# A macaron block of three stages on eight cores: how the second tile of the first FFN is transposed, which load comes first, and where residual rows live

## The edit

TensorE now transposes position 1 as well, after the whole of the first R, into four PSUM banks that ScalarE and VectorE copy into xT. The first R is six groups interleaved over the chunks and two groups after them. GpSimd's queue loads w_fr ahead of the rows of position 1. The rows of position 2 are loaded once w_fr is in. In all FFN positions the first group of K and of R waits for the mixed chunks one by one, and the first group of V for the squared chunks. VectorE's order in position 16 becomes: prepare 17, prepare 18, mix K of 17, then gates with the R mixing between them; before, 18 was prepared after the K mixing. ScalarE begins its mixing of 17 after the fifth tanh instead of after the eighth. The fourth residual block of position 0, and that of position 23, have a buffer of their own (xp0), so neither waits for a store. The homes of x in later positions shift by some buffers. The arithmetic is the same.

```diff
@@ -191,8 +201,10 @@
         for b in range(4):
             if n == 0:
                 home = (xr[b][:], d_xr[b]) if b < NXR else xp_s[0]
+            elif n == 1:
+                home = xs_s[b]
             elif n <= NT:
-                home = (xs_s[0:4] + xp_s)[(4 * (n - 1) + b) % 7]
+                home = (xp_s[1:] + xs_s[0:4] + xp_s[:1])[(4 * (n - 2) + b) % 7]
             elif n <= 2 * NT:
                 home = xp_s[(4 * (n - 1) + b) % NXP]
             else:
...
@@ -206,6 +218,18 @@
         x, loaded, value, _ = x_home[n, b]
         return (x, d_x1[b], 16) if n == 1 else (x, loaded, value)
 
+    def residual(p, b):
+        q = xr_no(p, b)
+        if (p, b) == (0, 3):
+            return xp[0][:], d_xp[0], 16
+        if (p, b) == (NPOS - 1, 3):
+            return xp[0][:], d_xp[0], 16 * (sum(h[1] is d_xp[0] for h in x_home.values()) + 1)
+        return xr[q % NXR][:], d_xr[q % NXR], 16 * (q // NXR + 1)
+    def xt_landed(e, n):
+        e.wait_ge(d_xT, 64 * (n - 1))
     def rows(p, b):
         k = p % NT
         return slice(k * TT + b * 128, k * TT + (b + 1) * 128)
...
@@ -217,16 +241,18 @@
         return (Y1, Y2, Y)[p // NT]
 
 
-    def pe_first_transposes(t):
-        psb = [banks.take(t, ("T", 0, k))[:].bitcast(BF16) for k in range(4)]
-        for b in range(4):
-            t.wait_ge(v_norm, b + 1)
-            for cc in range(8):
-                k, c = divmod(cc, 2)
-                op = t.transpose(out=psb[k][:, c * 512 + b * 128:c * 512 + (b + 1) * 128],
-                                 in_=xn[:, b, cc * 128:(cc + 1) * 128], identity=idb[:])
-                if b == 3 and c == 1:
-                    banks.done(op, ("T", 0, k))
+    def pe_transposes(t, n):
+        ks = range(4)
+        psb = {k: banks.take(t, ("T", n, k))[:].bitcast(BF16) for k in ks}
+        for b in range(4):
+            t.wait_ge(v_norm, 4 * n + b + 1)
+            for k in ks:
+                for c in range(2):
+                    cc = 2 * k + c
+                    op = t.transpose(out=psb[k][:, c * 512 + b * 128:c * 512 + (b + 1) * 128],
+                                     in_=xn[:, b, cc * 128:(cc + 1) * 128], identity=idb[:])
+                if b == 3:
+                    banks.done(op, ("T", n, k))
 
     def pe_first_k(t):
         ps = [banks.take(t, ("K", 0, jc)) for jc in range(8)]
...
@@ -241,33 +267,38 @@
                     banks.done(op, ("K", 0, jc))
 
     def pe_first_r(t):
-        ps = {}
+        ps = [banks.take(t, ("R", 0, g)) for g in range(6)]
         for cc in range(8):
             t.wait_ge(v_mix, 8 + cc + 1)
             if cc % 2 == 0:
                 t.wait_ge(d_w0["w_fr"][cc // 2], 16)
-            for g in range(8):
+            for g in range(6):
                 b, h = divmod(g, 2)
-                if cc == 0:
-                    ps[g] = banks.take(t, ("R", 0, g))
                 op = t.matmul(out=ps[g][:], lhsT=xrT[:, cc, b * 128:(b + 1) * 128],
                               rhs=wf1["r"][:, cc, h * 512:(h + 1) * 512], start=(cc == 0), stop=(cc == 7))
                 if cc == 7:
                     banks.done(op, ("R", 0, g))
...
+    def pe_wx(t, key, w, jc, act, act_half=0, mixed=None):
         ps = banks.take(t, key)
         for cc in range(8):
             if act_half and cc == 4:
                 t.wait_ge(act_xa, act_half)
+            if mixed is not None:
+                t.wait_ge(v_mix, mixed + cc + 1)
             op = t.matmul(out=ps[:], lhsT=w[:, cc, jc * 128:(jc + 1) * 128], rhs=act[:, cc, :],
                           start=(cc == 0), stop=(cc == 7))
         banks.done(op, key)
 
-    def pe_xw(t, key, w, g, act):
+    def pe_xw(t, key, w, g, act, made=None, n=0):
         ps = banks.take(t, key)
         b, h = divmod(g, 2)
         for cc in range(8):
+            if made is not None:
+                t.wait_ge(made, n + cc + 1)
             op = t.matmul(out=ps[:], lhsT=act[:, cc, b * 128:(b + 1) * 128],
                           rhs=w[:, cc, h * 512:(h + 1) * 512], start=(cc == 0), stop=(cc == 7))
         banks.done(op, key)
...
@@ -275,25 +306,25 @@
     def pe_k(t, p):
         if p == NT * 2:
             t.wait_ge(d_w2["w_fk"], 16)
-        t.wait_ge(v_mix, 16 * ffn_no(p) + 8)
         for jc in range(8):
-            pe_wx(t, ("K", p, jc), (wf1 if p < NT else wf2)["k"], jc, xkT)
+            pe_wx(t, ("K", p, jc), (wf1 if p < NT else wf2)["k"], jc, xkT,
+                  mixed=None if jc else 16 * ffn_no(p))
 
     def pe_r(t, p):
         if p == NT * 2:
             t.wait_ge(d_w2["w_fr"], 16)
-        t.wait_ge(v_mix, 16 * ffn_no(p) + 16)
         for g in range(8):
-            pe_xw(t, ("R", p, g), (wf1 if p < NT else wf2)["r"], g, xrT)
+            pe_xw(t, ("R", p, g), (wf1 if p < NT else wf2)["r"], g, xrT,
+                  None if g else v_mix, 16 * ffn_no(p) + 8)
 
     def pe_v(t, p):
         if p == 0:
             t.wait_ge(d_w["w_fv"], 16)
         if p == NT * 2:
             t.wait_ge(d_w2["w_fv"], 16)
-        t.wait_ge(act_ka, 8 * ffn_no(p) + 8)
         for g in range(8):
-            pe_xw(t, ("V", p, g), (wf1 if p < NT else wf2)["v"], g, ka1 if p == 1 else kaT)
+            pe_xw(t, ("V", p, g), (wf1 if p < NT else wf2)["v"], g, ka1 if p == 1 else kaT,
+                  None if g else act_ka, 8 * ffn_no(p))
 
     def pe_attn(t, p):
...
@@ -395,57 +428,71 @@
                      transpose=True).then_inc(d_xT, 16)
 
     def store(sy, p, b):
-        q = 4 * p + b
         if is_attn(p):
             banks.evacuated(sy, ("AV", p, b, 1))
         else:
             sy.wait_ge(vy.sem, 4 * ffn_no(p) + b + 1)
-        sy.dma_start(out=target(p)[rows(p, b), :], in_=xr[q % NXR][:]).then_inc(d_st[q % NXR], 16)
-    def last_store(sy):
+        sy.dma_start(out=target(p)[rows(p, b), :], in_=residual(p, b)[0]
+                     ).then_inc(d_s0 if (p, b) == (0, 3) else d_st[xr_no(p, b) % NXR], 16)
+    def load_last(sy):
         p, b = NPOS - 1, 3
-        x = xr[(4 * p + b) % NXR]
+        prior = max(k for k in x_home if x_home[k][1] is d_xp[0])
+        sy.wait_ge(v_norm, 4 * prior[0] + prior[1] + 1)
+        sy.dma_start(out=residual(p, b)[0], in_=source(p)[rows(p, b), :]).then_inc(d_xp[0], 16)
...
+    def sync_first(sy):
+        sy.wait_ge(d_w0["w_fr"][3], 16)
+        for b in range(4):
+            load_x(sy, 2, b)
+        for b in range(4):
+            transpose_block(sy, 2, b)
+        for b in range(4):
+            store(sy, 0, b)
+        for b in range(4):
+            load_x(sy, 3, b)
     def sync_ffn(sy, p):
...
@@ -510,9 +558,9 @@
         g.wait_ge(d_xr[1], 16)
         load_w_pieces(g, "w_fk", wf1["k"])
         pool_rstd(g, 0, 1, 4)
+        load_w_pieces(g, "w_fr", wf1["r"])
         for b in range(4):
             g.dma_start(out=x_block(1, b)[0], in_=X[rows(1, b), :]).then_inc(d_x1[b], 16)
-        load_w_pieces(g, "w_fr", wf1["r"])
         load_w(g, "w_fv", wf1["v"], d_w["w_fv"])
         g.dma_start(out=brep[:], in_=BVR).then_inc(d_brep, 16)
         for n in range(1, NPOS):
...
-    def act_first_xt(s, k):
-        ps = banks.wait(s, ("T", 0, k))
-        if k == 0:
-            s.wait_ge(v_carry, 1)
+    def act_xt(s, n, k):
+        ps = banks.wait(s, ("T", n, k))
+        s.wait_ge(v_carry, n + 1)
         op = s.copy(out=xT[:, 2 * k:2 * k + 2, X0:X0 + TT],
                     in_=ps[:].bitcast(BF16).rearrange("p (c t) -> p c t", c=2))
-        banks.release(op, ("T", 0, k))
+        banks.release(op, ("T", n, k))
 
     def act_mix(s, n, i):
         m = 16 * ffn_no(n) + i
         cc = i % 8
         om = omk if i < 8 else omr
-        if n == 0:
-            banks.evacuated(s, ("T", 0, cc // 2))
+        if n < 2:
+            banks.evacuated(s, ("T", n, cc // 2))
...
@@ -592,28 +639,34 @@
         banks.release(op, ("R", p, g))
 
     def act_first_two(s):
+        act_xt(s, 0, 0)
+        act_mix(s, 0, 0)
+        act_mix(s, 0, 1)
+        act_xt(s, 0, 2)
+        for i in range(2, 16):
+            act_mix(s, 0, i)
         act_first_ka(s)
-        for i in range(8):
-            act_mix(s, 1, i)
         for g in range(8):
             act_tanh(s, 0, g)
-        for i in range(8, 16):
+        act_xt(s, 1, 0)
+        act_xt(s, 1, 2)
+        for i in range(16):
             act_mix(s, 1, i)
         act_ka_of(s, 1)
 
     def act_ffn(s, p):
         n = p + 1
         mixes = n < NPOS and not is_attn(n)
-        early = mixes and prepared_at(n) < p
+        first = 2 if n < NPOS and prepared_at(n) < p else 4
         if p > 1:
             act_ka_of(s, p)
         for g in range(8):
             act_tanh(s, p, g)
-            if early and 2 <= g < 6:
-                act_mix(s, n, 2 * (g - 2))
-                act_mix(s, n, 2 * (g - 2) + 1)
+            if mixes and first <= g < first + 4:
+                act_mix(s, n, 2 * (g - first))
+                act_mix(s, n, 2 * (g - first) + 1)
         if mixes:
-            for i in range(8 if early else 0, 16):
```

(179 more changed lines are left out.)

22 lines of the change are left out of this document (10 added, 12 removed).

## The computation

```python
def layernorm(x): ...                       # over the last axis, eps 1e-5
def ffn(x):                                 # x (B, T, 1024); W_k, W_r, W_v are 1024 x 1024
    x_prev = shift(x, 1)                    # the row before, zero for the first
    r = sigmoid((mu_r * x + (1 - mu_r) * x_prev) @ W_r.T)
    k = (mu_k * x + (1 - mu_k) * x_prev) @ W_k.T
    return r * (square(relu(k)) @ W_v.T)
def attn(x):
    xn = layernorm(x, g, b)
    q, k, v = split(xn @ qkv_w + qkv_b)
    k = elu(k * sigmoid(xn @ gate_w + gate_b)) + 1
    q = elu(q) + 1
    a = tril(q @ k.T)
    return (a @ v) / (sum(q * cumsum(k)) + 1e-6)
x = x + 0.5 * ffn(layernorm(x))             # x (16, 2048, 1024) float32
x = x + attn(x)
x = x + 0.5 * ffn(layernorm(x))
```

## Where the time went without the edit

| what | value |
|---|---|
| time, median of 3 runs | 1408.17 us (1406.45 to 1450.51) |
| profiled execution: its own time | 1407.29 us |
| its span, slowest core (core 6) | 1405.7 us (cores 1400.0 to 1405.7) |
| granted TensorE clock, mean of a core | 0.989 to 0.993 |
| PE (TensorE matmul) busy | 1355.4 us, 96% |
| DVE / ACT / POOL busy | 851.7 / 603.5 / 118.6 us |
| share of PE in the chain that ended last | 88% |
| PE waiting in the whole span, the largest | 17.9 us at L263 for DVE L729, once; 16.0 us at L226 for xn (4 times); 4.6 us at L263 for the gate L744, once; 3.2 us at L238; 1.5 us at L271 |
| granted clock, 48 to 55 / 55 to 65 / 65 to 72 / 72 to 80 us | 1.00 / 0.67 / 0.50 / 0.79 |

### One profiled run, no edit

How to read it: one execution, slowest core, us unless ns; L and a number is a source line. 1 busy time by engine, 2 the same in 40 slices (tenths; PEclk the granted TensorE clock), 3 DMA queues, 4 the chain that set the end, 5 groups by cost and what they waited for, 6 DMA issues and landing times.

```text
span 1405.7 us, 20929 instructions; the slowest of 8 cores (1400.0 to 1405.7 us)
## 1 busy us (share of the span) xinstructions
PE 1355.4 (96%) x6608; PEld 642.7 (46%) x6608; DVE 851.7 (61%) x1468; ACT 603.5 (43%) x980; POOL 118.6 (8%) x222
## 2 busy tenths in 40 slices
PE   4599999999999999999999999999999899999998
PEld 2244444444444454454554445454454344444443
DVE  6377866776376846447137674725634886667553
ACT  4354666656341414224214232422334465665552
POOL 3111111110010100001001010100101110110000
PEclk9899999999999999999999999999999999999999
DMA  8977888765524233140140605023498275565532
GB/s 189 188 166 233 231 217 225 191 209 135 143 103 115 96 106 93 44 165 16 31 165 16 195 23 179 25 50 146 88 167 284 80 224 184 173 195 150 150 120 75
DMA packets 141899, 196.23 MB, mean 140 GB/s; under 512 B 102496, under 2 KB 102496, under 8 KB 140256
## 3 DMA queue, kind: packets, MB, share of 16 engines
q1 hardware_dynamic: 138192, 171.57, 40.2%
q0 software_dynamic: 3600, 23.33, 9.6%
HBM read 141.65 MB, written 50.33 MB: 137 GB/s over the span
## 4 chain that ended last, share of the span: by engine, by line
PE 88%; DVE 4%; SPq 3%; DMA 2%; ACT 2%; issue 1%; POOL 0%; DVEq 0%; ACTq 0%; POOLq 0%
PE ps L263 37%; PE ps L271 34%; PE ps L342 8%; PE ps L324 8%; SPq L394 3%; DVE bst L682 2%; DVE RC L729 1%; ACT RC L556 1%; DMA xr<-x 1%; DMA xT<-xn 1%; ACT xT L563 0%; DMA xr<-y2s 0%; POOL rstd L489 0%; DMA y1s<-xr 0%; ACT RC L591 0%
## 5 line engine op out<-in xcount | busy, mean ns | idle before, releaser
L263 PE MATMUL ps<-xT,RA 128*128 128x512 bf16 x1536 | 333.1, 379 | 0.8 <-ACT xT L563 0.8
L729 DVE SCALAR_TENSOR_TENSOR RC<-xT,cols_s,RC 128x512 bf16<-128x512 bf16 x256 | 185.1, 747 | 127.1 <-ACT RC L556 127.1
L556 ACT ACTIVATE RC<-xT,cder 128x512 f32<-128x512 bf16 x256 | 175.8, 718 | 160.9 <-DVE RC L729 141.3
L263 PEld LDWEIGHTS ps<-xT,RA 128*128 128x128 bf16 x1536 | 149.9, 98 | 182.0 <-issue 2.3
L744 DVE SCALAR_TENSOR_TENSOR RB<-RC,ps 128x512 f32<-128x512 f32 x128 | 87.3, 685 | 84.7 <-PE ps L271 72.0
L631 ACT ACTIVATE RC<-ps,cder 128x512 f32<-128x512 f32 x64 | 43.9, 687 | 213.4 <-PE ps L263 213.4
L486 POOL TENSOR_SCALAR vare<-mv 128x1 f32<-128x1 f32 x96 | 31.4, 328 | 1088.7 <-DVE mv L684 1088.7
L342 PE MATMUL ps<-RB,RC 128*128 128x342 bf16 (+2 forms) x796 | 121.3, 312 | 0.0
L263 PE MATMUL ps<-RC,RA 128*128 128x512 bf16 x512 | 114.6, 385 | 4.6 <-DVE RB L744 4.6
L324 PE MATMUL ps<-RC,RB 128*128 128x512 bf16 (+3 forms) x640 | 119.0, 347 | 0.0
L263 PE MATMUL ps<-RC,RB 128*128 128x512 bf16 x448 | 99.3, 383 | 17.9 <-DVE RC L729 17.9
(11 more groups left out here) (78 smaller groups left out, 1274.0 us busy)
## 6 DMA issues: line engine op xcount, KB each, us to landing
xr<-x SPq DMA_DIRECT2D x32, 512.0 KB, 6.4
y1s<-xr SPq DMA_DIRECT2D x32, 512.0 KB, 3.3
xr<-y1s SPq DMA_DIRECT2D x32, 512.0 KB, 6.0
y2s<-xr SPq DMA_DIRECT2D x32, 512.0 KB, 3.2
xr<-y2s SPq DMA_DIRECT2D x32, 512.0 KB, 5.4
y<-xr SPq DMA_DIRECT2D x31, 512.0 KB, 3.0
xp<-y1s SPq DMA_DIRECT2D x28, 512.0 KB, 7.7
xp<-y2s SPq DMA_DIRECT2D x16, 512.0 KB, 7.8
```

Of the source, the lines that this page charges most:

```text
L263: op = t.matmul(out=ps[:], lhsT=w[:, cc, jc * 128:(jc + 1) * 128], rhs=act[:, cc, :], start=(cc == 0), stop=(cc == 7))
L556: s.activation(out=u32[:, m % 2, :], in_=xT[:, cc, X0 - 1:X0 - 1 + TT], func=AF.Identity, scale=om[:, cc:cc + 1]).then_inc(act_u, 1)
L729: v.scalar_tensor_tensor(out=dst[:, cc, :], in0=xT[:, cc, X0:X0 + TT], scalar=mu[:, cc:cc + 1], in1=u32[:, m % 2, :], op0=ALU.mult, op1=AL ...
```

## Timing with the edit

Run time went down by 0.86%.

The changed kernel takes 1396 us: its runs on record are 1393.58, 1395.68 and 1396.26 us, against 1406.45 and 1408.17 us before. The ratio is 0.9914, 95% interval 0.9885 to 0.9943, so 12.1 us (0.86% of 1408) are won: faster, by less than 2%. (Runs in which the chip slowed some cores, 1484 us here and 1451 and 1626 us of the kernel before, are left out of every comparison, and where a profiled run is one of them only its other cores are read.) The profiled execution took 1396.26 us; its slowest core, now core 7, has a span of 1394.6 us, the others 1387.7 to 1392.2 us.

The account below looks back on a forecast made before the run. TensorE was taken to bound the kernel, so its idle or slowed time won moves the end one for one: 7 + 1.5 + 7 + 0.7, about 16 us, less about 1 for new waits. Predicted 1392 us, range 1386 to 1400.

Parts of the forecast that it names:

- the second FFN: Position 16: preparing 18 during the DMA transposes and mixing from the fifth tanh start gates about 10 us earlier; 7 us back.
- the tail: End of the kernel: the last residual's wait goes, giving some 0.7 us.
- the gap of the opening: Behind the first R: with TensorE transposing, K of position 1 ends near 80.5 instead of 87.7 us; 7 us won.
- The transposes: Opening, on TensorE: 4 x 1.0 us of transposes plus 1.9 us of copies, putting the first mixing near 60 us.
- The first R: Opening: the first R ends at 54.6 us, the start of the 17.9 us wait before K of position 1.
- The low clock in K of position 1: K of position 1: about 1.5 us goes to the low clock that the gap leaves.
- V of position 1: The residual block that waited for a reload gets its own buffer, taking away the 1.5 us wait there.
- The rival, late rows of position 1: Opening: rows queue behind w_fr and land only near 60 us; with position 16's tanh stalled, 1409 us; no separate chance given.

## Looking back

### Why the prediction was partly wrong

The forecast was 1392 us in a range of 1386 to 1400, a gain of about 16 us. The time, 1396 us, lies in the range, but the gain is 12.1 us: one step was wrong in sign and one was too large.

**The main cause of the 12.1 us.** TensorE bounds the kernel, and it lost time in two places that the change mends about equally. In position 16, the first of the second FFN, K of the next position waited 4.6 us for a gate, because VectorE prepared position 18 between mixing and gating; it then ran its first matmuls at a granted clock of 0.50 (the lower of the two levels, 1.2 GHz; core 6, 1108 to 1112 us). With only position 16's part of the change (VectorE's order, ScalarE's mixing from the fifth tanh on, one load issued earlier), the stretch from K of 16 to R of 17 fell from 62.0 to 55.2 us on average and the kernel took 6.1 us less. In the opening, four DMA transposes held the mixing of position 1 while other loads filled the DMA engines: SyncE's row of them in the kernel before (core 6) took 23.28 us:

```profile
39.48 23.28 SPq L394 DMA_TRANSPOSE xT<-xn  x4
```

With TensorE transposing instead, and the first group of K waiting chunk by chunk, the gap from the end of the first R to K of position 1 shrank from 17.7 to 5.3 us on the mean core, while the first K and R together became 2.1 us longer and K of position 1 5.0 us. What was won is that the last mixed chunk came 5.3 us earlier, at 67.2 instead of 72.5 us on the slowest cores. With the opening and the residual buffers alone changed, the kernel took 7.2 us less. The parts of the opening (the transposes on TensorE, the order of the loads, the waiting chunk by chunk) weren't changed one by one, so their shares stay open.

**Right: the second FFN, 7 us forecast, 6.8 measured.** The step was that preparing 18 while the DMA transposes of 17 run lets the gates begin about 10 us earlier. They began 5.8 us after V of 16 instead of 17.8, and K of 17 took 13.98 us for 16.72. Crediting ScalarE's earlier mixing as well was needless: with it put back, K of 16 to R of 17 stayed at 55.0 to 55.3 us. VectorE in the kernel before, core 6, from its first statistics of 18 (L682) to its first gate (L744):

```profile
1096.72 1.28 DVE L682 BATCH_NORM_STATS2 bst<-xp 128x6 f32<-128x512 f32 x2
...
1106.59 0.68 DVE L744 SCALAR_TENSOR_TENSOR RB<-RC,ps 128x512 f32<-128x512 f32 x1
```

In the changed kernel, core 7, the first gate (L795) comes right behind the mixing of K:

```profile
1091.66 0.68 DVE L795 SCALAR_TENSOR_TENSOR RB<-RC,ps 128x512 f32<-128x512 f32 x1
```

**Right: the tail.** From the last V to the end of the slowest core, 19.27 us became 18.68, the 0.7 us forecast within 0.1.

**Mis-sized: the gap of the opening, 7 us forecast, 5.3 measured on the mean core.** The mechanism held: on core 7 the first mixing began at 60.20 us ("near 60"), and the last mixed chunk came at 67.2 ("near 67"). That these two times came out was luck: the first R ended 2 us later than assumed, and the transposes with the first copies took 3.6 us (56.63 to 60.20) instead of 5.9. Of the terms:
- The transposes were put at 4.0 us, from four rows of 1.01 us at the kernel's start. They took 1.95 us for all 32, in one unbroken row straight behind the first R. The granted clock reads 1.00 there and over the early rows alike, so why eight took 1.01 us at the start stays open. The Trainium skill, page "TensorE: Matmul & The Clock Gate", section "Wait — 56ns, not 53.3ns?", gives 55.6 ns from one 128-column matmul to the next at 2.4 GHz, and 106.7 ns at 1.2 GHz. By that rule 32 of them would take 1.8 us, as an estimate; the trace agrees with 1.95.
- The first R was taken to end at the same time. It ended 2 us later, since it now asks for six PSUM banks before its first matmul and waited 2.0 us for ScalarE to empty them. On five of the eight cores its 48 matmuls then took about 12.2 us instead of 10.5, with a granted clock of 0.50 to 0.69 from 41 to 44 us (0.53 on core 7). With the banks taken one by one, first K to end of first R fell from 33.0 to 30.8 us on the mean core, the 30.9 of the kernel before.
- The low clock in K of position 1 was put at 1.5 us. It cost about 2.6 on core 7: 58 matmuls took 15.10 us, where the packed rate (13.81 us from one set of 64 to the next) makes it 12.5. While the first group is paced by the mixing, a matmul every 0.8 us, the granted clock stays at 0.50, and it climbs only after the packed stream begins.

The granted clock in those stretches of the changed kernel, core 7 (window, its length, busy time and instructions of TensorE, its weight load, VectorE, ScalarE and GpSimd, then the clock, the DMA share and GB/s):

```profile
38.00:41.00 3.00, 1.15 (x6) 0.30 (x4) 0.00 (x0) 3.00 (x7) 0.00 (x0) 1.00 0.99 232
41.00:44.00 3.00, 2.87 (x7) 1.04 (x8) 1.29 (x2) 3.00 (x7) 0.00 (x0) 0.53 1.02 354
44.00:48.00 4.00, 4.00 (x19) 1.78 (x18) 3.73 (x9) 1.89 (x4) 1.96 (x4) 0.93 1.11 303
```
```profile
62.00:68.00 6.00, 4.17 (x8) 0.78 (x9) 5.23 (x9) 4.89 (x8) 0.00 (x0) 0.50 0.61 204
68.00:72.00 4.00, 4.00 (x11) 1.43 (x10) 3.49 (x6) 3.31 (x5) 0.00 (x0) 0.51 0.00 0
72.00:76.00 4.00, 4.00 (x20) 1.86 (x19) 3.54 (x8) 3.65 (x7) 0.00 (x0) 1.00 0.00 0
```

**Wrong in sign: V of position 1.** The step was that a residual block with a buffer of its own takes away the 1.5 us wait, and that only some 1 us of new waits would come. The 1.5 us were read on the slowest core; over the eight cores that wait was 0.3 us on average, so there was less to win. The buffer isn't the block's alone either: the third block of position 3's rows is loaded into it next. The block's wait did go, but the stretch from V of 0 to K of 2 grew from 41.8 to 43.0 us on average and from 43.1 to 46.1 on the slowest core of each profile, with a wait of 2.84 us and then 32 matmuls in 8.74 us instead of 7.07. The chain, on the changed kernel's slowest core, 103 to 133 us (L731 is VectorE's statistics of position 3 and L742 its normalizing; L780 and L603 are VectorE's and ScalarE's mixing of position 2, L638 ScalarE's tanh):

```profile
105.57 1.29 DVE L731 BATCH_NORM_STATS2 bst<-RA 128x6 f32<-128x512 f32 x2 [7.25 <-DMA RA<-x]
...
109.02 1.28 DVE L731 BATCH_NORM_STATS2 bst<-RA 128x6 f32<-128x512 f32 x2 [1.85 <-DMA RA<-x]
...
115.14 1.77 DVE L742 TENSOR_SCALAR xn<-xp,mv,rstd 128x1024 bf16<-128x1024 f32 x2
...
116.83 1.40 DVE L780 SCALAR_TENSOR_TENSOR RC<-xT,cols_s,RC 128x512 bf16<-128x512 bf16 x2
117.67 1.38 ACT L603 ACTIVATE RC<-xT,cder 128x512 f32<-128x512 bf16 x2 [13.95 <-DVE RC L780]
...
118.96 0.58 ACT L638 ACTIVATE RC<-ps 128x512 f32<-128x512 f32 x1
```

Three of the four loads of position 3's rows were issued from 64 us on before, and the fourth at 86.6; now all four go out behind the four stores of position 0, two at 98.8 us and two at 103.5. VectorE stands 9.1 us for them, prepares 3, and only then mixes position 2; ScalarE, whose program has mixing steps between its tanh, stands in them for 13.95 us, so the tanh that frees a bank for V comes late. The Trainium skill, page "Perfetto Trace Analysis", section "Tensor Engine Instruction (MATMUL, LD_WEIGHTS)", says that ScalarE and VectorE work strictly in the order of their queues. By that rule the tanh can't pass the mixing; the trace agrees, its tanh starting at 118.96 us, right behind. The prediction had named this stall, ScalarE's tanh behind its mixing, but for position 16, where it didn't come.

How tightly TensorE's wait hangs on the mixing is read from the traces of four kernels (the changed one, and those with three of these loads issued early, with the banks of the first R taken one by one, and with position 16 put back). On all 28 of their 32 cores that waited, VectorE's first mixing step of position 2 began 4.21 or 4.22 us plus the wait after V of position 1 had begun, with waits from 0.17 to 4.93 us; on the four others it began 1.5 to 3.9 us after, and TensorE didn't wait.

With VectorE mixing before it prepares position 3, and nothing else changed, the wait was gone on all eight cores, the stretch took the packed 41.4 us, and the kernel took 1392.5 us. That is 3.2 us under the changed kernel's median, though the kernel before took 1410.05 us beside it, and 5.6 by the ratios to the kernel before, 0.9874 and 0.9914, whose intervals (0.9860 to 0.9889, 0.9885 to 0.9943) just overlap, so the size isn't certain. Both are more than the mean core's 1.6. The span of the slowest core fell from 1394.6 to 1391.3 us, and the slowest core of the changed kernel was the one with the longest wait, 2.84 us. Issuing three of the four loads early took only 0.4 us off the mean wait: the third block shares its buffer with the residual that has to be stored first, and VectorE still stood 3.5 to 8.4 us for it. And with the first R's banks taken one by one, V of 0 began 2.4 us earlier on the mean core, but the mixing of position 2 only 0.5 us earlier, so that TensorE's mean wait grew by 1.9 us, from 1.2 to 3.1. With VectorE in this order, the opening up to K of position 2 is thus bound by these late rows as soon as TensorE is early.

**The rival, late rows of position 1, didn't happen.** Their last block was normalized at about 53 us, ahead of the transposes at 56.6 us. No wait of TensorE in the opening led back to the new order of those loads; it wasn't put back by itself, so what it alone brings stays open. Nor was it taken apart why the rows of position 3 gain so little: with the banks taken one by one their loads were issued 2.1 us earlier on core 7, yet VectorE began on them only 0.6 us earlier (104.97 for 105.57 us). The DMA share is 1.01 there (98 to 104 us, core 7 of the changed kernel).

The sum, 7 + 1.5 + 7 + 0.7 less 1, should have read, on the mean core, 5.3 - 1.2 + 6.8 + 0.6: 11.5 us; the mean of the eight spans fell by 11.6.

### What to carry to other kernels

When an in-order engine works on a position further ahead before it serves the present one, whatever that far work waits for, a load above all, holds the present one too: put the work that another engine waits for first. Follow each transfer that a change moves to a later place until its first reader, even if it is two stages on. After a gain at the front of a packed pipeline, look for the next thing whose time of arrival hardly moves: here it took back what came earlier.

### What the runs showed of the hardware

- Four DMA transposes of 128x1024 bf16 blocks took 23.28 us in SyncE's queue while weight loads shared the DMA engines, and 7.29 us in the changed kernel, where they came after those loads. Median time to landing: 8.4 us over the eight transposes of the first 135 us before, 3.2 us over the four after.
- After a pause of 2.0 us in TensorE's dense stream the granted clock read 0.50 to 0.69 in the stretch from 41 to 44 us on five of the eight cores of one execution, and the 48 matmuls there took 1.7 us longer. On the other three, after the same pause, it read 1.00, and the same 48 matmuls took 10.52 us.
- The length of one and the same wait varied between the cores of one execution: 16.8 to 19.6 us before K of position 1 in the kernel before, and 0.3 to 2.8 us, more than its mean of 1.2, in V of position 1 after the change.
